# Key-value weights fetched during the queries, first heads expanded beside the last queries, and another engine order in the experts

### What does this kernel compute?

```python
# layer on x (2, 4096, 4096)
q  = rmsnorm(x @ wq_a.T) @ wq_b.T            # rank 1024, 32 heads of 64 + 64 (rotary)
ckv, k_pe = split(x @ wkv_a.T)               # 256 + 64
kv = rmsnorm(ckv) @ wkv_b.T                  # 32 heads of 64 (keys) + 128 (values)
q_pe, k_pe = rope(q_pe), rope(k_pe)
out = softmax(causal(q @ k.T * scale)) @ v   # 4096 keys
x = layernorm(x + out @ wo.T)
# experts: 64 of rank 8, top 16 by a router of 16 dimensions
gate = softmax over the top 16 of (x @ Wq.T) @ keys.T
z = (x @ A.T) * gate                         # 512 wide
x = layernorm(x + (z @ B.T) * 2)
```

### What was edited?

Five things. (1) The second block of x is loaded behind the query weights `wqa` instead of ahead of them, and the phases of the first two groups take the order of the others. (2) The first wait of TensorE for the constants moves to the first transpose. (3) `wkvb` is fetched behind the last query weights, ahead of the barrier; buffers are laid out anew for this, and `mrow` becomes one buffer. (4) Eight `k` units (keys of heads 0 and 1) and eight `v` units (values of head 0) run one at a time behind the queries of heads number 16 to 31 of the order; the rotary part of the first two key buffers is copied ahead of the queries; four more `k` units go between head 0's maxima. (5) In the experts the transposes of tile t+1 run inside the down product of tile t, the router's second product in its middle; ScalarE and VectorE take another order.

```diff
     v["K"] = [m(f"K{i}", o, 8 * KB) for i, o in enumerate(
-        [(136 + 8 * i) * KB for i in range(4)] + [184 * KB + 512, 192 * KB + 512])]
+        [136 * KB, 184 * KB + 256] + [(128 + 8 * i) * KB for i in range(2, 6)])]
...
     for b in range(8):
-        order += [((-1, b), "k", b), ((-1, b), "v", b)]
-        if b == 3:
-            order.append(((-1, b), "m", 0))
-    order += [((-1, 8), "k", 8 + b) for b in range(4)]
+        order += [((-1, 16 + 2 * b), "k", b), ((-1, 17 + 2 * b), "v", b)]
+    order.append(((-1, 35), "m", 0))
+    order += [((-1, 36 + b), "k", 8 + b) for b in range(4)]
...
-FRONT = [("kv", 0), ("kv", 1), ("tk", 0), ("own", 0), ("tk", 1), ("tq", 0), ("own", 1)]
-for _g in range(2, 8):
-    FRONT += [("kv", _g), ("tq", _g - 1), ("own", _g), ("tk", _g)]
+FRONT = []
+for _g in range(8):
+    FRONT += [("kv", _g)] + [("tq", _g - 1)] * (_g > 0) + [("own", _g), ("tk", _g)]
 FRONT += [("tq", 7)]
...
     for q in range(4):
-        pool_x(pool, d, v, s, 1, q)
-    for q in range(4):
         pool.dma_start(v["wqa"][:, q * 8192:(q + 1) * 8192],
                        d["wqa_r"][:, q * 8192:(q + 1) * 8192]).then_inc(s[f"wqa{q}"], 16)
+    for q in range(4):
+        pool_x(pool, d, v, s, 1, q)
...
+    for c in range(2):
+        pool.dma_start(v["wkvb"][c], d["wkvbT"][c * 128:(c + 1) * 128, :]).then_inc(s["wkvb"], 16)
     pool.wait_ge(s["coso"], 32)
...
-    for c in range(2):
-        pool.dma_start(v["wkvb"][c], d["wkvbT"][c * 128:(c + 1) * 128, :]).then_inc(s["wkvb"], 16)
     for i in range(2, 6):
...
 def pe_program(pe, v, s):
-    pe.wait_ge(s["const"], 7 * 16)
...
             mm.then_inc(s["q_rot"], 1)
+
+        for unit in WORK.get((-1, n), []):
+            if n == 16:
+                pe.wait_ge(s["wkvb"], 32)
+            pe_work(pe, v, s, unit)
     stage_end(pe, s, 1)
-    pe.wait_ge(s["wkvb"], 32)
     pe.wait_ge(s["kinit_k"], 2)
-    for b in range(8):
-        for unit in WORK[-1, b]:
-            if unit[0] != "m":
-                pe_work(pe, v, s, unit)
-        for g in range(b + 1):
-            pe_maxima(pe, v, s, 0, LAST[b] - b + g)
-        for unit in WORK[-1, b]:
-            if unit[0] == "m":
-                pe_work(pe, v, s, unit)
-    for unit in WORK[-1, 8]:
-        pe_work(pe, v, s, unit)
+    for t in range(NT):
+        for g in range(t + 1):
+            pe_maxima(pe, v, s, 0, LAST[t] - t + g)
+        for unit in WORK.get((-1, 32 + t), []):
+            pe_work(pe, v, s, unit)
...
-    pe_turn(pe, v, s, 0)
+    for q in range(4):
+        pe_turn(pe, v, s, 0, q)
     for t in range(8):
-        if t + 1 < 8:
-            pe_turn(pe, v, s, t + 1)
         pe_down(pe, v, s, t)
...
         mm = pe.matmul(p[f"psZ{t % 2}"][:], xT[:, kc * 128:(kc + 1) * 128], v["A"][kc],
                        start=(kc == 0), stop=(kc == 31))
-    mm.then_inc(s["z_mm"], 1)
-    pe.wait_ge(s["q_ev"], t + 1)
-    pe.matmul(p["psQ"][:, 128:192], v["qrT"], v["keys"], start=True, stop=True).then_inc(s["sc_mm"], 1)
+        if kc == 31:
+            mm.then_inc(s["z_mm"], 1)
+        if kc % 8 == 7 and t + 1 < 8:
+            pe_turn(pe, v, s, t + 1, kc // 8)
+        if kc == 15:
+            pe.wait_ge(s["q_ev"], t + 1)
+            pe.matmul(p["psQ"][:, 128:192], v["qrT"], v["keys"], start=True, stop=True).then_inc(s["sc_mm"], 1)
...
         act.copy(v["Q"][nope, h * 1024:(h + 1) * 1024], acc[nope, :]).then_inc(s["q_cp"], 1)
+        for unit in WORK.get((-1, n), []):
+            act_work(act, v, s, unit)
...
     for t in range(3):
         act_norm1(act, v, s, t)
-    act_turned(act, v, s, 0)
+        if t == 0:
+            for q in range(4):
+                act_turned(act, v, s, 0, q)
     for t in range(8):
-        if t + 1 < 8:
-            act_turned(act, v, s, t + 1)
         act.wait_ge(s["q_mm2"], t + 1)
         if t >= 1:
             act.wait_ge(s["sc_mm"], t)
         act.copy(v["qrT"], p["psQ"][0:16, 0:128]).then_inc(s["q_ev"], 1)
+        if t + 1 < 8:
+            act_turned(act, v, s, t + 1, 0)
+            act_turned(act, v, s, t + 1, 1)
+        act_router(act, v, s, t)
+        if t + 3 < 8:
+            act_norm1(act, v, s, t + 3)
+        if t + 1 < 8:
+            act_turned(act, v, s, t + 1, 2)
+            act_turned(act, v, s, t + 1, 3)
+        if t >= 1:
+            act_gated(act, v, s, t - 1)
         if t >= 2:
             act_norm2(act, v, s, t - 2)
-        if t + 3 < 8:
-            act_norm1(act, v, s, t + 3)
-        if t >= 1:
-            act_gated(act, v, s, t - 1)
-        act_router(act, v, s, t)
+    act_gated(act, v, s, 7)
     act_norm2(act, v, s, 6)
-    act_gated(act, v, s, 7)
     act_norm2(act, v, s, 7)
...
+    dve.wait_ge(s["tk_ev"], 8)
+    for i in range(2):
+        r = slice(64, 128) if i == 0 else slice(0, 64)
+        dve.tensor_copy(v["K"][i][r, :], v["kpe"][r, :]).then_inc(s["kinit_k"], 1)
...
     for t in range(8):
+        dve_gate(dve, v, s, t)
         if t >= 1:
             dve_second(dve, v, s, t - 1)
-        dve_gate(dve, v, s, t)
-        if t >= 1:
             dve_stats2(dve, v, s, t - 1)
```

More of the change, by code:

```diff
@@ L220, in layout @@
     v["wqb"] = [m(f"wqb{i}", o * KB, 16 * KB) for i, o in enumerate((48, 64, 144, 160))]
-    v["pe_scr"] = m("pe_scr", 192 * KB, 2 * KB)
-    v["a_scr"] = m("a_scr", 194 * KB, 4 * KB, F32)
-    v["b_scr"] = m("b_scr", 198 * KB, 2 * KB)
+    v["pe_scr"] = m("pe_scr", 1 * KB, 2 * KB)
+    v["a_scr"] = m("a_scr", 180 * KB, 4 * KB, F32)
+    v["b_scr"] = m("b_scr", 6 * KB, 2 * KB)
     v["wkvb"] = [m(f"wkvb{c}", (112 + 12 * c) * KB, 12 * KB) for c in range(2)]
     v["K"] = [m(f"K{i}", o, 8 * KB) for i, o in enumerate(
-        [(136 + 8 * i) * KB for i in range(4)] + [184 * KB + 512, 192 * KB + 512])]
-    v["Vx"] = [m(f"Vx{i}", 168 * KB + 8448 * i, 8448) for i in range(2)]
+        [136 * KB, 184 * KB + 256] + [(128 + 8 * i) * KB for i in range(2, 6)])]
+    v["Vx"] = [m("Vx0", 192 * KB + 256, 8448), m("Vx1", 176 * KB, 8448)]
     v["P"] = [m(f"P{i}", (40 + i if i < 8 else 10 + i) * KB, KB) for i in range(RING)]
@@ L231, in layout @@
     v["mt"] = m("mt", 6 * KB, 2 * KB)
-    v["mrow"] = [m("mrow0", 200 * KB + 512, 2 * KB), m("mrow1", 16 * KB, 2 * KB)]
+    v["mrow"] = m("mrow", 200 * KB + 512, 2 * KB)
     v["wsh"] = m("wsh", 202 * KB + 512, 256)
@@ L557, in pe_shift @@
     r = n % 4 * 32
-    m = v["mrow"][h % 2][r:r + 2, t * 128:(t + 1) * 128]
+    m = v["mrow"][r:r + 2, t * 128:(t + 1) * 128]
     pe.matmul(v["p"][f"s2_{n % 3}"][:].rearrange("p (b q) -> p b q", q=128), v["wsh"][r:r + 2, :],
@@ L606, in pe_program @@
         elif ph == "tk":
+            pe.wait_ge(s["const"], 7 * 16)
             pe.wait_ge(s["kv_cn"], 4 * (g + 1))
             pe.wait_ge(s["kv_kp"], g + 1)
-            if X_EV[ph, g] >= 2:
+            if g >= 1:
                 pe.wait_ge(s["x_ev"], X_EV[ph, g] - 1)
@@ L713, in pe_program, with pe_turn @@
     pe_up(pe, v, s, 7)
[L716 to L725, removed]
+def pe_turn(pe, v, s, t, q):
+    pe.wait_ge(s["n1"], t * 4 + q + 1)
+    if t * 4 + q >= 2:
+        pe.wait_ge(s["t_ev"], t * 4 + q - 1)
+    for b in range(8):
+        mm = pe.transpose(v["p"][f"psT{q % 2}"][:, b * 128:(b + 1) * 128],
+                          v["x1"][t][:, (q * 8 + b) * 128:(q * 8 + b + 1) * 128], v["idn16"])
+    mm.then_inc(s["t_mm"], 1)
 def pe_down(pe, v, s, t):
@@ L787, in act_program @@
         act.copy(v["Q"][nope, h * 1024:(h + 1) * 1024], acc[nope, :]).then_inc(s["q_cp"], 1)
+        for unit in WORK.get((-1, n), []):
+            act_work(act, v, s, unit)
     stage_end(act, s, 1)
     act.wait_ge(s["kinit_d"], 2)
-    for b in range(9):
-        for unit in WORK[-1, b]:
+    for t in range(NT):
+        for unit in WORK.get((-1, 32 + t), []):
             act_work(act, v, s, unit)
@@ L882, in act_work @@
         act.wait_ge(s["mr_mm"], n + 1)
-        act.copy(v["mrow"][h % 2][:, q * 512:(q + 1) * 512], wk[:].bitcast(BF16)[:, 0:512]).then_inc(s["mr_ev"], 1)
+        act.copy(v["mrow"][:, q * 512:(q + 1) * 512], wk[:].bitcast(BF16)[:, 0:512]).then_inc(s["mr_ev"], 1)
     else:
@@ L909, in act_norm1, with act_turned @@
         act.activation(xq, xq, AF.Identity, bias=mv[:, 4:5], scale=mv[:, 3:4]).then_inc(s["n1"], 1)
-def act_turned(act, v, s, t):
-    if t >= 2:
+def act_turned(act, v, s, t, q):
+    if t >= 2 and q == 0:
         act.wait_ge(s["z_mm"], t - 1)
[L915 to L918, removed]
+    act.wait_ge(s["t_mm"], t * 4 + q + 1)
+    act.copy(v["xT"][t % 2][:, q * 1024:(q + 1) * 1024],
+             v["p"][f"psT{q % 2}"][:]).then_inc(s["t_ev"], 1)
 def act_gated(act, v, s, t):
@@ L995, in dve_program @@
     ms.then_inc(s["kinit_d"], 1)
-    for i in range(2):
-        r = slice(64, 128) if i == 0 else slice(0, 64)
-        dve.tensor_copy(v["K"][i][r, :], v["kpe"][r, :]).then_inc(s["kinit_k"], 1)
     dve.memset(v["mt"], 0.0)
```

### What did one profiled run look like?

How to read it: one execution, slowest core, us unless ns; L and a number is a source line. 1 busy time by engine, 2 the same in 40 slices (tenths; PEclk the granted TensorE clock), 3 DMA queues, 4 the chain that set the end, 5 groups by cost and what they waited for, 6 DMA issues and landing times.

```text
span 2620.1 us, 57354 instructions; the slowest of 8 cores (2610.0 to 2620.1 us)
## 1 busy us (share of the span) xinstructions
PE 2391.4 (91%) x20232; PEld 1409.2 (54%) x20232; DVE 1208.7 (46%) x2456; ACT 1328.5 (51%) x2177; POOL 147.7 (6%) x160
## 2 busy tenths in 40 slices
PE   3699999569999999999999999999999999997684
PEld 2356643126666666666666666666644444444341
DVE  0011135336666666666666666666502111123454
ACT  0012234228888878888887888877710000006532
POOL 1000025500000000000000000000001010000000
PEclk9799999759999999999999999999999999998887
DMA  9987870300000000000000000000056665470112
GB/s 156 160 144 130 133 117 1 65 2 2 2 2 2 2 2 2 2 2 2 2 2 2 2 2 2 2 2 2 2 113 139 147 133 110 103 143 24 73 65 96
DMA packets 31515, 137.30 MB, mean 52 GB/s; under 512 B 3472, under 2 KB 7952, under 8 KB 21264
## 3 DMA queue, kind: packets, MB, share of 16 engines
q0 software_dynamic: 17168, 99.76, 22.4%
q1 hardware_dynamic: 14080, 33.88, 3.7%
HBM read 216.59 MB, written 16.78 MB: 89 GB/s over the span
## 4 chain that ended last, share of the span: by engine, by line
PE 86%; ACT 4%; DMA 3%; DVE 3%; issue 2%; another core or an unknown queue 1%; POOLq 0%; POOL 0%; DVEq 0%; ACTq 0%; SPq 0%
PE psE L698 16%; PE s L572 12%; PE pv L590 10%; PE s L543 10%; PE s L559 7%; PE psK L464 5%; PE psO L477 5%; PE wk L509 5%; PE psC L640 4%; PE psY L764 3%; PE s L569 3%; PE wk L500 2%; PE s L542 2%; DMA x<-x_r 2%; DVE st L1162 1%
## 5 line engine op out<-in xcount | busy, mean ns | idle before, releaser
L1067 DVE TENSOR_REDUCE pm<-s 128x1 f32<-128x512 f32 x1152 | 761.4, 687 | 416.2 <-PE s L543 407.0
L895 ACT ACTIVATE P<-s,consts 128x512 bf16<-128x512 f32 x1152 | 729.8, 685 | 121.4 <-PE s L572 108.9
L590 PE MATMUL pv<-Vx,P 128*128 128x129 bf16 x4608 | 449.6, 220 | 0.0
L698 PE MATMUL psE<-wo,Q 128*128 128x512 bf16 x2048 | 444.0, 380 | 5.5 <-DMA wo<-wo_r 4.5
L543 PE MATMUL s<-K,Q 128*128 128x512 bf16 x1152 | 441.4, 384 | 4.3 <-DVE pm L1067 4.0
L572 PE MATMUL s<-Q,K 128*128 128x128 bf16 x4608 | 377.4, 220 | 0.0
L590 PEld LDWEIGHTS pv<-Vx,P 128*128 128x128 bf16 x4608 | 329.4, 97 | 77.4 <-issue 0.3
L572 PEld LDWEIGHTS s<-Q,K 128*128 128x128 bf16 x4608 | 280.4, 98 | 132.9 <-issue 102.8
L698 PEld LDWEIGHTS psE<-wo,Q 128*128 128x128 bf16 x2048 | 200.7, 98 | 248.5 <-issue 8.3
L559 PE MATMUL s<-mrow,wsh 2*128 2x512 bf16 x1152 | 235.1, 384 | 0.3 <-ACT P L895 0.2
L901 ACT ACTIVATE mv<-mv,consts 128x1 f32<-128x1 f32 x8 | 2.3, 283 | 440.8 <-DVE mv L1109 440.8
(11 more groups left out here) (120 smaller groups left out, 1859.0 us busy)
## 6 DMA issues: line engine op xcount, KB each, us to landing
x<-x_r POOLq DMA_DIRECT2D x32, 1024.0 KB, 22.8
wo<-wo_r POOLq DMA_DIRECT2D x32, 1024.0 KB, 8.6
xres<-x_own SPq DMA_DIRECT2D x16, 1024.0 KB, 9.8
out<-x SPq DMA_DIRECT2D x32, 512.0 KB, 3.0
wqa<-wqa_r POOLq DMA_DIRECT2D x4, 2048.0 KB, 100.9
wqb<-wqb_r POOLq DMA_DIRECT2D x4, 2048.0 KB, 23.7
A<-A_r POOLq DMA_DIRECT2D x32, 128.0 KB, 8.5
B<-B_r POOLq DMA_DIRECT2D x4, 1024.0 KB, 17.3
```

The costliest lines, as they stand in the source:

```text
L590: mm = pe.matmul(out, v["P"][n % RING][:, b * 128:(b + 1) * 128], v["Vx"][h % 2][:, kb * VSTRIDE:kb * VSTRIDE + 129], start=(kb == 0), sto ...
L698: mm = pe.matmul(p[f"psE{t}"][:], v["Q"][:, h * 1024 + t * 128:h * 1024 + t * 128 + 128], v["wo"][k % 3][:, j * 512:(j + 1) * 512], start= ...
L895: act.activation(v["P"][n % RING], v["p"][f"s2_{n % 3}"][:], AF.Exp, scale=v["scale"]).then_inc(s["ex"], 1)
L1067: dve.reduce_max(pm[:, t * 8 + g:t * 8 + g + 1], v["p"][f"s1_{n % 2}"][:], axis=AX).then_inc(s["mx"], 1)
```

### What were the times without the change?

| | before |
|---|---|
| median of 3 runs | 2624.77 us |
| profiled execution: time / span of its slowest core | 2621.6 us / 2620.1 us |
| PE busy | 2391.4 us (91%) |
| DVE, ACT, POOL busy | 1208.7, 1328.5, 147.7 us |
| chain that ended last | PE 86%, ACT 4%, DMA 3%, DVE 3%, issue 2% |

### What happened to the run time?

New time over old: 0.9668, so faster.

| | before | after |
|---|---|---|
| median of 3 runs | 2624.77 us | 2537.09 us |
| ratio of the kernels | | 0.9668, 95% interval 0.9640 to 0.9696: faster |
| profiled execution: time / span of its slowest core | 2621.6 / 2620.1 us | 2537.1 / 2535.6 us |
| PE busy | 2391.4 us (91%) | 2373.5 us (94%) |
| DVE, ACT, POOL busy | 1208.7, 1328.5, 147.7 us | 1212.9, 1328.0, 146.2 us |

The account below looks back on a forecast made before the run. TensorE was taken to bound the kernel almost everywhere (2391 us busy of 2620). Savings of 5 (front), 50 (queries to attention) and 40 us (experts) sum to 95 off 2625, so 2530 us, range 2505 to 2562.

Parts of the forecast that it names:

- 5 us forecast: Front, before the third group's queries: query weights loaded ahead of the second block of x save 5 us.
- the same bytes arrive as late: Front: with the query weights ahead of the second block of x, the transfers end no earlier (128.93 us before).
- The second step: Front: behind the last transfer only one quarter of the keys remains, about 5 us, the normalization chain being hidden.
- 50 us net forecast: Last query matmul to first scores: 98 us shrink to 36 to 40; less 8 us for units, 50 us saved.
- the 0.5 us forecast: Queries: each of the 16 units run beside them costs TensorE about 0.5 us, 8 us in all.
- the fixed part: Queries to scores, beside 27.5 us of maxima: about 4 us shift row and late units, 4 us barrier, last rotation, memsets.
- 40 us forecast: Experts: 35 us from shorter tile periods and some 5 us from an earlier start on the first tile.
- starting on the first tile after one normalization instead of three gives some 5 more: Experts, first tile: starting after one normalization instead of three saves some 5 us beyond the periods' 35 us.
- the final tail stays: Experts, end of the kernel: the final tail stays as it was, no gain or loss counted.
- The forecast of 24 and 20 us: Experts, tile periods: from 27.5 us to 24 while ScalarE still normalizes the first result, 20 after; 35 us saved.
- The way to the other side: Experts' periods stay at 27 us or more, units slow queries 1.5 us a head: only about 30 us remain, 2595 us.

### Why was the prediction right in total, and where its terms were off?

The forecast was 2530 us, 95 us less; measured were 2537.09 us, 87.7 less, ratio 0.9668. The main cause of the gain is idle time of TensorE taken out of two places: 52.3 us between the queries and attention, for 6.7 us more of queries, and 36.6 us in the experts. 4.2 us came from the front of the slowest core. The buffers' new places cost attention nothing that shows (1342.7 and 1344.4 us). The forecast had no term for the clock: in the experts 6.6 of the 36.6 us are the same matmuls at a higher mean granted clock, 0.89 for 0.84.

**The front: 5 us forecast, 3.6 to 4.6 measured.** The forecast said that the same bytes arrive as late, and that only a shorter piece of work is left behind the last of them. The second step holds: in the mean of the eight cores 24.8 us lay between the last wait for a transfer and the third group before, 19.3 after. The first holds within 2 us: the last wait ends at 129.7 us before and 131.9 after, and at 131.9 and 132.2 us in two kernels on one chip with the old and the new order. On the mean of the eight cores the first query matmul starts at 354.0 us before and 350.4 after; with the old order put back beside two other small changes it was 355.6 against 351.0 on the same chip.

**Queries to attention: 50 us net forecast, 45.6 measured.** The mechanism was right and is shown by a run. With the key-value weights fetched early but the 16 units left behind the barrier, the stretch to the first scores took 75.0 us: 98.5 before, 46.2 with the whole change. So the early transfer, with two key buffers filled early, was worth 23.5 us, and moving the units 28.8 us, for which the queries grew from 131.8 to 139.2 us. The first 16 units cost that much behind the barrier because TensorE's matmuls and ScalarE's evictions take turns there (about 1, 1.2 and 1 us for a pair of units in the chain of waits); beside the queries, where TensorE is the limit and ScalarE has time, each costs 0.44 us (the pace of a head goes from 4.11 to 4.55 us), close to the 0.5 us forecast. The mis-sized term is the fixed part: the forecast gave 4 us to barrier, last rotation and memsets, and 4 us to the shift row and late units. In the trace the first maximum starts 9.6 us behind the last query matmul (500.27 - 490.66), and the step for the shift row alone holds VectorE's maxima up for 5.3 us (509.43 to 514.69). 3.1 us of that is a cast of 16 columns that waits for GpSimd, of which the kernel before gave no sign: there GpSimd's copies ended at 513.5 us and the cast came at 541.8. With the copies started behind the cast it took 0.20 us, and the stretch was 3.1 us shorter on the cores with the same granted clock.

**Experts: 40 us forecast, 36.6 measured, by two errors that cancel in part.** The step "starting on the first tile after one normalization instead of three gives some 5 more" failed. With three normalizations first again the stage took 223.8 us against 224.0. ScalarE works in program order: the first tile's transposes are copied sooner, but its copy for the router stands behind the two further normalizations, so TensorE, which now begins the router product 7.2 us behind the projection and not 16.1 us, then waits 6.3 us for that copy in the middle of the down product. The first up product comes 5.1 us later than before. The step "the final tail stays" failed too: it grew from 26.1 to 30.3 us, since the last up product, which no longer waits 11.4 us for its gated copy, now waits 4.2 us for VectorE, busy with the statistics of the tile before. Against that the seven periods shrank by 46.0 us, not by 35: from 27.9 us in the mean to 25.7 to 26.7 for the first three and 22.1 falling to 9.1 for the rest. The forecast of 24 and 20 us was too low for the early tiles and too high for the last. It had taken two waits for the gated copy, 6.6 and 11.4 us, as the bounds for all; from the second tile to the last they were 6.6, 6.9, 8.2, 1.1, 1.1, 5.9 and 11.4 us. The sum is 46.0 - 5.1 - 4.2, the 36.6 us but for rounding: the total was right in part by luck.

**What shortened the periods** hangs, for the largest part, on the place of one operation of ScalarE. With only the second normalization put back ahead of the gated copy, the stage took 258.2 us, 34.1 of the 36.6 us gone, and the first three periods were as long as before the change. Whether moving it alone in the kernel before would have brought as much, no run shows. A tile's ring runs: up product, router product, copies, exponential, first normalization of a later tile, two copies, gated copy, up product. What ScalarE does ahead of the gated copy puts off the next up product once TensorE has done its other products (it waits 5.1 us there in the early tiles, and 10.8 to 11.1 us with the second normalization in that place), although ScalarE is busy only 121 of 224 us. Put ahead of the down product again, the transposes cost 17.4 us, of which 11.2 at the first tile alone; the gate put back behind the residual sums cost 12.5 us. These three add to 64 us, more than the whole: they are not shares, each is the cost of one link while the others are short. ScalarE's longest wait in the profile before, for the gate, 78.6 us, was mostly harmless: with it back at 76.6 us the stage was 12.5 us longer.

**The way to the other side** that the forecast named (a gated copy held up behind a normalization and two copies, periods of 27 us or more, queries slower by 1.5 us a head, 2595 us) is what the early tiles do: TensorE waits 5.1 us there and the period is 25.7 to 26.7 us. But that is still 4 to 6 us less than the 29.9 to 32.4 us of the same tiles before, and the late tiles, for which no first normalization is left, have periods of 22.1 us and less. The interleaved units slowed the queries by 0.44 us a head, not 1.5.

### What carries over to other kernels?

In a stage where engines hand tiles around in a ring, write down the ring and count what each in-order engine does between its input and the output that the next engine waits for; work that nobody waits for goes behind that output, however idle the engine looks (here one normalization of 5.7 us a tile, 34.1 us in all). Work that is cheap on the limiting engine but slow in ping-pong with another belongs beside a stage where the other has time, and its inputs must be fetched a stage earlier. A long wait isn't necessarily a costly one (ScalarE's 78.6 us for the gate: 12.5): put it back alone before believing it.

### What did the runs show of the hardware?

A VectorE cast of 16 columns took 3.27 us (3.27 to 3.44 on the eight cores) instead of 0.20 us while GpSimd copied between SBUF buffers, and ended as GpSimd's last copy did; with the copies started behind it, it took 0.20 us. The reductions from PSUM beside the same copies kept their 0.69 us. The Trainium skill, page "SBUF — State Buffer", section "Who interferes with whom", states this: a copy or cast of VectorE can need the port pair that GpSimd holds for its whole instruction, and then blocks fully, while reductions never do. The traces here agree with it on both sides: 3.27 to 3.44 us for the cast beside the copies and 0.20 us ahead of them, 0.69 us for a reduction in either case.

TensorE's granted clock, which has two levels, 1.2 and 2.4 GHz, can differ between cores that run the same pattern of short matmuls with waits for VectorE between them. In the first maxima it was 0.50, the lower level, on all eight cores; in those behind the cast its mean was 0.57 on seven cores, 0.73 on 23 and 0.83 on two, of 32 in four kernels, and they took 23.3, 22.0 and 20.7 us. Why a core got one or the other the traces don't tell. A difference of a microsecond in such a stretch is to be read on all cores, beside their granted clock, and not on the slowest alone.
